# Attention scores as two 64-row, 256-column products on two row groups

## The chip, the core and the metric

The kernel runs on one core of one Trainium2 chip. The metric is the device time of one execution in microseconds; before the change the median of 3 runs is 187.02 us (186.5 to 188.18). The engines are TensorE (PE; its weight loads have a row of their own, PEld), VectorE (DVE), ScalarE (ACT), GpSimd (POOL) and SyncE (SP). Each runs its own program in order, and they meet at semaphores.

## The reference

Two layers of gated cross attention, each followed by a feed-forward part, over x of 2 x 512 x 128. The change touches only the first layer's attention: 16 heads of 8 columns, 32 keys for each of the two batch rows.

```python
q = (x @ Wq + bq).reshape(B, N, NUM_HEADS, HEAD_DIM)
k = (y @ Wk + bk).reshape(B, M, NUM_HEADS, HEAD_DIM)
v = (y @ Wv + bv).reshape(B, M, NUM_HEADS, HEAD_DIM)
scores = jnp.einsum('bnhd,bmhd->bhnm', q, k) * scale
attn = jax.nn.softmax(scores, axis=-1)
out = jnp.einsum('bhnm,bmhd->bnhd', attn, v).reshape(B, N, IMAGE_DIM)
h = jax.nn.relu(out @ W1 + b1)
return h @ W2 + b2
```

After it come a mixture of 8 experts with one expert for a token, an attention with ternary weights, and a feed-forward part with 4-bit weights and activations. They are not changed.

## The kernel before, in words

The 1024 tokens are 8 tiles of 128 (T = 8, HT = 4 for each batch row). The queries lie as qT, 128 model columns on the partitions and tokens along the free dimension. The keys lie as kbd, a block-diagonal matrix of 128 partitions and 16 heads x 32 keys = 512 columns: in a head's 32 columns only that head's 8 partitions are not zero. One product of a tile of qT with kbd (L694) so gives the scores of all heads, 128 tokens x 512. Heads 0 to 7 use partitions 0 to 63 and columns 0 to 255 alone, heads 8 to 15 the others.

All products here have fp32 operands. TensorE runs each as two instructions, each with its own load of 128 columns; a transpose of fp32 is one.

PSUM has 8 banks of 512 fp32 columns, each a tensor of its own (bank0 to bank7). What they hold in this stage: scores in banks 0 and 1 by turns, exT in 2 and 3 by turns, value products in 4 and 5 by turns, oT in 6 (first batch row) and 7 (second).

The order on each engine is written out by hand. TensorE, in iteration i of T + 4: scores of tile i (L694), the four transposes of the exponentials of tile i-2 (L708), the four value products of tile i-3 (L718), and the transpose of the normalised output of tile i-4 (L726). In iteration T + 1 two products of constants (keep_clock, L648) stand ahead of the transposes, in T + 3 three more. ScalarE, in iteration i of T + 2: copy of the scores of tile i out of PSUM (into the tile h1T), exponential of tile i-1 (L420), copy of exT of tile i-2. All copies are recorded at L387, the helper evac. After the loop ScalarE copies oT of the first batch row, runs L433 for a weight quantisation that VectorE goes on with (L1167), and copies oT of the second. VectorE takes the row maxima of the scores (L1137) and normalises the outputs (reciprocal L1152, product L1153); POOL subtracts the maxima (L312).

Waits that the change touches: the transposes of tile t wait for the copy of exT of tile t-2 (semaphore exT_ready at t-1), the value products of tile t for its own copy. Scores of tile i wait for the copy of scores i-2. The transposes at L726 wait for nothing but their input. After the loop TensorE runs three more products of constants and then the first feed-forward product (L736, into banks 0 to 3).

Of the kernel before, what the change touches and what calls it, by code (L numbers as in the profile page):

```python
# [12 lines left out]
F32 = mybir.dt.float32  # L13
# [7 lines left out]
P = 128  # L21
B, N, D = 2, 512, 128
M, DC = 32, 96
T = B * N // P
HT = T // B
H, DH = 16, 8
# [61 lines left out]
def build(nc, x, pk_a, pk_c, pk_h, pk_l, pk_f, moe_w1x, moe_w2, out):  # L88
# [7 lines left out]
    with ExitStack() as ctx:  # L96
# [17 lines left out]
        def C(name, rows=P):  # L114
            return pc[0:rows, PK_C[name]]
# [7 lines left out]
        ident = C("ident")  # L123
# [7 lines left out]
        kT, kbd, vx = sb("kT", [P, B * M]), sb("kbd", [P, B, H, M]), sb("vx", [P, B, NC, VW])  # L131
        qT, mx = sb("qT", [P, B * N]), sb("mx", [P, 2, H])
        sd, ex, exT = sb("sd", [P, 2, H, M]), sb("ex", [P, 2, H * M]), sb("exT", [P, 2, H * M])
        rd, oN, oT = sb("rd", [P, 2, NC, HC]), sb("oN", [P, T, D]), sb("oT", [P, B * N])
        h1T = sb("h1T", [P, B, 2, N])
        scores = h1T[:, 0].rearrange("p c (h m) -> p c h m", m=M)
# [73 lines left out]
        hd, hr, hq4 = (spare[:, 2 * I4 * n:2 * I4 * (n + 1)].rearrange("p (k n) -> p k n", k=2) for n in range(3))  # L210
        hqT = spare[:, 6 * I4:6 * I4 + 2 * IC * P].rearrange("p (k c n) -> p k c n", k=2, c=IC)

        bank = [ctx.enter_context(nc.psum_tensor(f"bank{i}", [P, 512], F32)) for i in range(8)]

        def score_pairs(b):

# [20 lines left out]
        s = {n: sem(n) for n in names}  # L237
# [143 lines left out]
        def _(act):  # L381
# [4 lines left out]
            def evac(dst, src):  # L386
                return nc.scalar.activation(dst, src, ACT.Copy)  # L387
# [3 lines left out]
            def half(ap, b):  # L391
                return ap[:, b * N:(b + 1) * N]
# [11 lines left out]
            for i in range(T + 2):  # L404
                if i < T:
                    k = i % 2
                    act.wait_ge(s["s_psum"], i + 1)
                    if i >= 2:
                        act.wait_ge(s["s_shifted"], i - 1)
                    evac(scores[:, k].rearrange("p h m -> p (h m)"), bank[k][:]).then_inc(s["s_copied"], 1)  # L410
                if i == 1:
                    normalised(1)
                if i == 2:
                    queries(1)
                if 1 <= i <= T:
                    t = i - 1
                    act.wait_ge(s["s_shifted"], t + 1)
                    if t >= 2:
                        act.wait_ge(s["exT_psum"], t - 1)
                    nc.scalar.activation(ex[:, t % 2, :], sd[:, t % 2].rearrange("p h m -> p (h m)"), ACT.Exp,  # L420
                                         scale=float(DH) ** -0.5).then_inc(s["exp_ready"], 1)
                if i >= 2:
                    t = i - 2
                    act.wait_ge(s["exT_psum"], t + 1)
                    if t >= 2:
                        act.wait_ge(s["o_psum"], t - 1)
                    evac(exT[:, t % 2, :], bank[2 + t % 2][:]).then_inc(s["exT_ready"], 1)
            for b in range(B):
                act.wait_ge(s["oT_psum"], HT * (b + 1))
                evac(half(oT, b), bank[6 + b][:]).then_inc(s["oT_ready"], 1)  # L430
                if b == 0:
                    act.wait_ge(s["w4_over"], 1)
                    nc.scalar.activation(wab[:], wv[:], ACT.Abs, scale=2.0 ** 22).then_inc(s["w4_abs"], 1)  # L433
# [162 lines left out]
            for i in range(T + 2):  # L596
# [16 lines left out]
                if i >= 2:  # L613
                    t = i - 2
# [7 lines left out]
        def _(pe):  # L622
# [16 lines left out]
            def tok(ap, t):  # L639
                return ap[:, t * P:(t + 1) * P]  # L640

            def half(ap, b):
                return ap[:, b * N:(b + 1) * N]
# [34 lines left out]
            for b in range(B):  # L678
                nc.tensor.matmul(bank[1][:, b * P:(b + 1) * P], A("ctx4", DC)[:, b * P:(b + 1) * P], A("Wv", DC), start=True, stop=False)
                mm = nc.tensor.matmul(bank[1][:, b * P:(b + 1) * P], C("ones", 1), A("bv", 1), start=False, stop=True)  # L680
# [3 lines left out]
            for i in range(T + 4):  # L684
                if i == 2:
                    transpose_half(0, 2, 1)
                if i == 1:
                    pe.wait_ge(s["kv_ready"], 1)
                if i < T:
                    pe.wait_ge(s["q_ready"], i // HT + 1)  # L690
                    pe.wait_ge(s["kbd_ready"], i // HT + 1)
                    if i >= 2:
                        pe.wait_ge(s["s_copied"], i - 1)
                    nc.tensor.matmul(bank[i % 2][:], tok(qT, i), kbd[:, i // HT].rearrange("p h m -> p (h m)"),  # L694
                                     start=True, stop=True).then_inc(s["s_psum"], 1)
                if i == 2:
                    queries(1)
                if i == T + 1:
                    pe.wait_ge(d_h, 16)
                    pe.wait_ge(s["s_copied"], T)  # L700
                    keep_clock(2, 0)
                if 2 <= i <= T + 1:
                    t = i - 2
                    pe.wait_ge(s["exp_ready"], t + 1)
                    if t >= 2:
                        pe.wait_ge(s["exT_ready"], t - 1)
                    for c in range(NC):
                        mm = nc.tensor.transpose(bank[2 + t % 2][:, c * P:(c + 1) * P], tok(ex[:, t % 2], c), ident)  # L708
                    mm.then_inc(s["exT_psum"], 1)
                if 3 <= i <= T + 2:  # L710
                    t = i - 3
                    pe.wait_ge(s["exT_ready"], t + 1)
                    if t < 2:
                        pe.wait_ge(s["q_ready"], B)
                    else:
                        pe.wait_ge(s["o_ready"], t - 1)
                    for c in range(NC):
                        mm = nc.tensor.matmul(bank[4 + t % 2][:, c * VW:(c + 1) * VW], tok(exT[:, t % 2], c), vx[:, t // HT, c, :],  # L718
                                              start=True, stop=True)
                    mm.then_inc(s["o_psum"], 1)  # L720
                if i == T + 3:
                    keep_clock(3, 0)
                if i >= 4:
                    t = i - 4
                    pe.wait_ge(s["o_ready"], t + 1)
                    nc.tensor.transpose(tok(bank[6 + t // HT], t % HT), oN[:, t, :], ident).then_inc(s["oT_psum"], 1)  # L726

            pe.wait_ge(s["s_copied"], T)
            pe.wait_ge(s["exT_ready"], T)
# [3 lines left out]
            for b in range(B):  # L733
                pe.wait_ge(s["oT_ready"], b + 1)
                for c in range(2):
                    nc.tensor.matmul(bank[2 * b + c][:], A("W1")[:, c * P:(c + 1) * P], half(oT, b),  # L736
                                     start=True, stop=True).then_inc(s["ff_hidden_psum"], 1)
            pe.wait_ge(s["o_ready"], T)
            gmax(1, DC, am[:, 0:1], 7)
            for b in range(B):  # L740
                pe.wait_ge(s["ff_hidden_ready"], 2 * b + 2)
                for j in range(HT):
                    o = bank[4 + b][:, j * D:(j + 1) * D]
                    for c in range(2):
                        mm = nc.tensor.matmul(o, tok(h1T[:, b, c], j), A("W2")[:, c * D:(c + 1) * D], start=(c == 0), stop=(c == 1))
# [4 lines left out]
            for c in range(IC):  # L750
                n = min(P, I4 - c * P)
                mm = nc.tensor.transpose(bank[2][0:n, c * P:(c + 1) * P], wq4[:, PK_F["down"]][:, c * P:c * P + n], ident)
# [3 lines left out]
            for b, name in enumerate(("gate", "up")):  # L756
                pe.wait_ge(s["var_ready"], B + b + 1)
                for c in range(IC):
                    n = min(P, I4 - c * P)
                    mm = nc.tensor.transpose(bank[4 + b][:, c * P:c * P + n], wq4[0:n, PK_F[name]][:, c * D:(c + 1) * D], ident[0:n, 0:n])  # L760
# [5 lines left out]
            for t in range(T):  # L766
                pe.wait_ge(s["xnT_ready"], B + t // HT + 1)
                o = bank[0][:, t * E:(t + 1) * E]
                mm = nc.tensor.matmul(o, tok(xnT, t), A("wg"), start=True, stop=True)
# [7 lines left out]
            for t in range(T):  # L777
                mm = nc.tensor.matmul(bank[2][0:E, 0:1], oh[:, t, :], HF("ones")[:, 0:1], start=(t == 0), stop=(t == T - 1))
            mm.then_inc(s["counts_psum"], 1)
            nc.tensor.matmul(rank, HF("tri"), oh[:], start=True, stop=False)  # L780
            for t in range(T - 1):
                rest = T - 1 - t
                nc.tensor.matmul(rank[:, t + 1:T, :], HF("ones"), oh[:, t:t + 1, :].broadcast_to([P, rest, E]),
                                 start=False, stop=False)
# [3 lines left out]
                             stop=True).then_inc(s["slots_psum"], 1)  # L788
# [12 lines left out]
            for t in range(T):  # L801
                pe.wait_ge(s["row_hot_ready"], t + 1)
                mm = nc.tensor.matmul(bank[4][:, 0:2 * SLOT_TILES], row_hot[:, t, :], tile_hot[:, t].rearrange("p a s -> p (a s)"),
                                      start=(t == 0), stop=(t == T - 1))
            mm.then_inc(s["tok_psum"], 1)
            for j in range(PD):
                for t in range(T):
                    pe.wait_ge(s[("slot_hot_ready", "slot1_hot_ready")[j]], t + 1)
                    mm = nc.tensor.matmul(bank[(6, 3)[j]][:, 0:P], xn[:, t, :], slot_hot[j][:, t, :], start=(t == 0), stop=(t == T - 1))  # L809
# [105 lines left out]
            for b in range(B):  # L915
                pe.wait_ge(s["text_ready"], b + 1)
                for j in range(HT):
                    mm = nc.tensor.matmul(score_pairs(b)[:, j], tok(fT, b * HT + j), kA[:, :, b * M:(b + 1) * M], start=True, stop=True)
# [3 lines left out]
            for b in range(B):  # L922
                pe.wait_ge(s["attn_ready"], b + 1)
                for j in range(HT):
                    mm = nc.tensor.transpose(bank[2 + b][0:M, j * P:(j + 1) * P], at[:, b * HT + j, 0, :], ident)
                mm.then_inc(s["atT_psum"], 1)
            keep_clock(2, 4)
            for b in range(B):
                pe.wait_ge(s["atT_ready"], b + 1)
                for j in range(HT):  # L930
                    mm = nc.tensor.matmul(bank[6 + b][:, j * M:(j + 1) * M], tok(half(atT[0:M], b), j), k01[:, b, :], start=True, stop=True)
# [4 lines left out]
            for b in range(B):  # L936
                pe.wait_ge(s["attn_ready"], B + b + 1)
                for j in range(HT):
                    mm = nc.tensor.transpose(bank[2 + b][0:2 * M, j * P:(j + 1) * P], at[:, b * HT + j].rearrange("p r m -> p (r m)"), ident)
# [11 lines left out]
            for b in range(B):  # L951
                pe.wait_ge(s["cat_q"], (1, 3)[b])
                for c in range(FC):
# [3 lines left out]
                    if n >= 4:  # L957
                        pe.wait_ge(s["f1_ready"], n - 3)
                    nc.tensor.matmul(bank[n % 4 + 2][:], f1[:, 0, c * P:(c + 1) * P], half(tq, b), start=True,
                                     stop=True).then_inc(s["f1_psum"], 1)  # L960
                if b == 0:
                    pe.wait_ge(s["cat_q"], 2)
                    for c in range(FC):
                        mm = nc.tensor.matmul(bank[0][:, c * B:(c + 1) * B], f1[:, 1, c * P:(c + 1) * P], aq[:], start=True, stop=True)
# [4 lines left out]
            for b in range(B):  # L969
                pe.wait_ge(s["hid_q"], FC * (b + 1))  # L970
                for j in range(HT):
                    for c in range(FC):
                        mm = nc.tensor.matmul(bank[b][:, j * D:(j + 1) * D], tok(hq[:, c, b], j), f2[:, c, :],
                                              start=(c == 0), stop=(c == FC - 1))
# [751 lines left out]
```

## Time and profile before

| | |
|---|---|
| median of 3 runs | 187.02 us |
| lowest, highest | 186.5, 188.18 us |
| the profiled execution | 187.47 us |
| its span, first to last instruction | 185.7 us |
| busy in that span: PE, PEld, DVE, ACT, POOL | 159.5, 112.8, 136.2, 87.5, 68.7 us |
| attention stage (first query product to L736) | 10.8 to 36.3 us |
| mean granted TensorE clock | 0.953 of full |

Times in the rows are counted from the span's start. Matmuls are pipelined: a row's duration holds the way through the array, so where rows follow one another it is the distance of their starts, or the chain of waits, that shows what one costs. The ends of matmuls are modelled. An engine's busy share is an average over stages with different limits.

### The profile page before, as it was taken

How to read it: one execution, taken by the hardware profiler on the slowest of the kernel's cores; microseconds unless marked ns; L12 is line 12 of the kernel's file. 1: busy time of each engine (PE TensorE's matmuls, PEld its weight loads, DVE VectorE, ACT ScalarE, POOL GpSimd, SP SyncE). 2: the span in 40 equal slices, each digit the busy share in tenths (PEclk: the TensorE clock that was granted, in tenths of full speed). 3: DMA queues.
4: the chain of work that ended last, by engine and by line, in shares of the span. 5: the costliest groups of instructions: out<-in, count | busy, mean ns of one | idle time of the engine just before them, and what ended most of it. 6: DMA issues, size and time to landing. Idle time of an engine off the chain costs nothing.

```text
span 185.7 us, 3278 instructions
## 1 busy us (share of the span) xinstructions
PE 159.5 (86%) x1004; PEld 112.8 (61%) x1004; DVE 136.2 (73%) x456; ACT 87.5 (47%) x218; POOL 68.7 (37%) x74
## 2 busy tenths in 40 slices
PE   7799999999879989999899668899687759777674
PEld 5554677767639989999699334563235226445453
DVE  0682488989877278886645982655989898999982
ACT  3025876686744233433310461412697458474642
POOL 0224464002105737877713220000000456986650
PEclk9969999999965799999999987999999999999999
DMA  6999500000306568776221000000000000000001
GB/s 176 387 353 312 144 0 2 2 4 0 113 0 166 179 173 217 178 223 193 78 86 44 0 2 0 0 4 0 2 0 0 0 0 2 4 0 28 0 28 57
DMA packets 10160, 14.65 MB, mean 79 GB/s; under 512 B 928, under 2 KB 6176, under 8 KB 10016
## 3 DMA queue, kind: packets, MB, share of 16 engines
q1 hardware_dynamic: 9232, 12.44, 22.2%
q0 software_dynamic: 768, 1.57, 3.2%
q10 hardware_dynamic: 144, 0.43, 0.9%
q8 instruction: 8, 0.13, 0.3%
q14 instruction: 8, 0.07, 0.1%
HBM read 12.15 MB, written 2.29 MB: 78 GB/s over the span
## 4 chain that ended last, share of the span: by engine, by line
PE 48%; DVE 32%; issue 7%; DMA 5%; POOL 4%; ACT 3%; DVEq 0%; POOLq 0%
PE bank L835 5%; PE bank L824 5%; PE bank L648 4%; PE bank L718 4%; PE bank L809 3%; PE bank L872 3%; DVE st L1068 3%; DVE w1t L1606 3%; PE bank L694 3%; DMA xg<-x_tokens,idx 3%; DVE sd L1644 2%; DMA xs<-in_x 2%; DVE hmax L1497 2%; PE bank L736 2%; PE bank L708 2%
## 5 line engine op out<-in xcount | busy, mean ns | idle before, releaser
L648 PE MATMUL bank<-ph 128*128 128x512 f16 x125 | 33.2, 397 | 1.2 <-DVE xup L1127 0.9
L301 POOL TENSOR_TENSOR rs<-ve,mhalf 128x4 f32<-128x4 f32 x8 | 8.3, 1032 | 62.4 <-DVE ve L1075 62.3
L648 PEld LDWEIGHTS bank<-ph 128*128 128x128 f16 x125 | 12.2, 103 | 13.6 <-issue 2.5
L317 POOL DMA_INDIRECT xg<-x_tokens,idx x13 | 14.3, 1102 | 14.1 <-DVE idx L1271 10.4
L835 PE MATMUL bank<-w,hT 128*128 x120 | 16.2, 278 | 1.4 <-issue 1.3
L824 PE MATMUL bank<-xgT,w1t 128*128 128x128 f32 x120 | 16.2, 278 | 0.0
L835 PEld LDWEIGHTS bank<-w,hT 128*128 128x128 f32 x120 | 14.6, 192 | 2.2 <-issue 2.2
L1300 DVE TENSOR_SCALAR hT<-bank,w1t 128x128 f32<-128x128 f32 x30 | 9.1, 344 | 8.6 <-PE bank L824 8.6
L387 ACT ACTIVATE xgT<-bank 128x128 f32<-128x128 f32 x15 | 4.2, 277 | 22.7 <-PE bank L816 17.7
L824 PEld LDWEIGHTS bank<-xgT,w1t 128*128 128x128 f32 x120 | 14.6, 192 | 0.1
L330 POOL DMA_INDIRECT y_tokens<-xg,tok_of x11 | 11.9, 1081 | 6.2 <-PE bank L816 3.0
L312 POOL TENSOR_TENSOR sd<-h1T,mx 128x512 f32<-128x512 f32 x8 | 9.3, 1170 | 10.3 <-DVE mx L1137 10.3
L1068 DVE BATCH_NORM_STATS2 st<-xs 128x6 f32<-128x128 f32 x32 | 7.2, 281 | 5.2 <-DMA xs<-in_x 5.0
L1137 DVE TENSOR_REDUCE mx<-h1T 128x16 f32<-128x512 f32 x8 | 5.5, 684 | 6.7 <-ACT h1T L387 6.7
L495 ACT ACTIVATE hT<-bank,w1t 128x128 f32<-128x128 f32 x30 | 9.3, 365 | 1.9 <-PE bank L824 1.9
L387 ACT ACTIVATE h1T<-bank 128x512 f32<-128x512 f32 (+1 forms) x12 | 6.3, 525 | 7.7 <-PE bank L694 4.0
L450 ACT ACTIVATE xn<-xs,negm 128x128 f32<-128x128 f32 x10 | 3.3, 390 | 13.0 <-DVE negm L1085 13.0
L694 PE MATMUL bank<-kbd,qT 128*128 128x512 f32 x16 | 8.8, 643 | 0.0
L376 POOL TENSOR_TENSOR w1t<-sd,w1t 128x352 f32<-128x352 f32 (+1 forms) x7 | 6.7, 960 | 5.2 <-ACT w1t L559 4.7
L665 PE MATMUL bank<-blank 128*128 128x256 f16 x44 | 7.3, 337 | 1.0 <-POOL blank L296 1.0
L718 PE MATMUL bank<-vx,exT 128*128 128x36 f32 x64 | 8.1, 273 | 0.0
L1010 PEld LDWEIGHTS bank<-wdT,w1t 128*128 128x128 f32 (+1 forms) x48 | 6.1, 190 | 2.9 <-ACT w1t L387 2.4
(285 smaller groups left out, 383.7 us busy)
## 6 DMA issues: line engine op xcount, KB each, us to landing
w1t<-in_moe_w1x SPq DMA_DIRECT2D x15, 322.0 KB, 3.5
pl<-in_pk_l SPq DMA_DIRECT2D x1, 1284.5 KB, 8.4
pf<-in_pk_f SPq DMA_DIRECT2D x1, 560.0 KB, 9.4
xs<-in_x SPq DMA_DIRECT2D x2, 256.0 KB, 4.4
y_tokens<-blank SPq DMA_DIRECT2D x1, 512.0 KB, 10.5
x_tokens<-xn SPq DMA_DIRECT2D x2, 256.0 KB, 2.2
h1T<-y_tokens SPq DMA_DIRECT2D x2, 256.0 KB, 3.8
pa<-in_pk_a ACTq DMA_DIRECT2D x1, 420.0 KB, 3.5
```

What stands on the lines that cost most here:

```text
L312: nc.gpsimd.tensor_tensor(sd[:, k], scores[:, k], spread(mx[:, k, :], M), ALU.subtract).then_inc(s["s_shifted"], 1)
L317: nc.gpsimd.indirect_dma_start(out=xg[:, t, :], out_offset=None, in_=x_tokens, in_offset=bass.IndirectOffsetOnAxis(ap=idx[:, t:t + 1], axi ...
L330: nc.gpsimd.indirect_dma_start(out=y_tokens, out_offset=bass.IndirectOffsetOnAxis(ap=tok_of[:, t:t + 1], axis=0), in_=xg[:, t, :], in_offs ...
L387: return nc.scalar.activation(dst, src, ACT.Copy)
L495: nc.scalar.activation(hT[:, t % 2, c, :], bank[t % 2][:, c * P:(c + 1) * P], ACT.Relu, bias=w1t[:, t, HID + D + c:HID + D + c + 1]).then_ ...
L648: nc.tensor.matmul(bank[k][:].rearrange("p (a b) -> p a b", b=P), HF("ones"), HF("ones").unsqueeze(1).broadcast_to([P, 4, P]), start=True, ...
L694: nc.tensor.matmul(bank[i % 2][:], tok(qT, i), kbd[:, i // HT].rearrange("p h m -> p (h m)"), start=True, stop=True).then_inc(s["s_psum"], 1)
L718: mm = nc.tensor.matmul(bank[4 + t % 2][:, c * VW:(c + 1) * VW], tok(exT[:, t % 2], c), vx[:, t // HT, c, :], start=True, stop=True)
L824: mm = nc.tensor.matmul(out[:, c * P:(c + 1) * P], w1t[:, t, c * P:(c + 1) * P], xgT[:, t, :], start=True, stop=True)
L835: mm = nc.tensor.matmul(bank[2 + t % 2][:, 0:D], hT[:, t % 2, c, :], w2[:, bass.ds(e, 1), c, :].rearrange("p a d -> p (a d)"), start=(c == ...
L1068: v.bn_stats(st[:, t, :], xs[:, t, :]).then_inc(s["bn_done"], 1)
L1300: v.tensor_scalar(hT[:, t % 2, c, :], bank[4 + t % 2][:, c * P:(c + 1) * P], w1t[:, t, HID + D + c:HID + D + c + 1], 0.0, ALU.add, ALU.max ...
```

## The change

The scores of a tile are computed as two products: partitions 0 to 63 with the 256 columns of heads 0 to 7, and partitions 64 to 127 with the 256 columns of heads 8 to 15. Each half writes its own bank. The eight banks become one tensor so that one ScalarE instruction can copy out of two neighbouring banks. Two tiles of scores by turns now hold four banks: 6 and 7 for even tiles, 0 and 1 for odd ones. To make room, exT has one bank (2) in place of two, and oT has one (3) in place of two. So the transposes of tile t wait for the copy of exT of tile t-1, ScalarE copies the first batch row's oT inside its loop, in iteration T behind the copy of exT, and the transpose of tile 4's output waits for that copy.

```diff
-        bank = [ctx.enter_context(nc.psum_tensor(f"bank{i}", [P, 512], F32)) for i in range(8)]
+        psum = ctx.enter_context(nc.psum_tensor("psum", [P, 8, 512], F32))
+        bank = [psum[:, i] for i in range(8)]
+
+        def score_banks(k):
+
+            return psum[:, 6 * (1 - k):6 * (1 - k) + 2, 0:H * M // 2]
...
# ScalarE
-                    evac(scores[:, k].rearrange("p h m -> p (h m)"), bank[k][:]).then_inc(s["s_copied"], 1)
+                    evac(scores[:, k].rearrange("p (g h) m -> p g (h m)", g=2), score_banks(k)).then_inc(s["s_copied"], 1)
...
-                    evac(exT[:, t % 2, :], bank[2 + t % 2][:]).then_inc(s["exT_ready"], 1)
-            for b in range(B):
-                act.wait_ge(s["oT_psum"], HT * (b + 1))
-                evac(half(oT, b), bank[6 + b][:]).then_inc(s["oT_ready"], 1)
+                    evac(exT[:, t % 2, :], bank[2][:]).then_inc(s["exT_ready"], 1)
+                if i == T:
+                    act.wait_ge(s["oT_psum"], HT)
+                    evac(half(oT, 0), bank[3][:]).then_inc(s["oT_ready"], 1)
+            for b in range(B):
+                if b == 1:
+                    act.wait_ge(s["oT_psum"], HT * B)
+                    evac(half(oT, b), bank[3][:]).then_inc(s["oT_ready"], 1)
...
# TensorE
-                    nc.tensor.matmul(bank[i % 2][:], tok(qT, i), kbd[:, i // HT].rearrange("p h m -> p (h m)"),
-                                     start=True, stop=True).then_inc(s["s_psum"], 1)
+                    for g in range(2):
+                        rows, heads = slice(g * P // 2, (g + 1) * P // 2), slice(g * H // 2, (g + 1) * H // 2)
+                        mm = nc.tensor.matmul(score_banks(i % 2)[:, g], tok(qT[rows], i),
+                                              kbd[rows, i // HT, heads].rearrange("p h m -> p (h m)"), start=True, stop=True)
+                    mm.then_inc(s["s_psum"], 1)
...
-                    if t >= 2:
-                        pe.wait_ge(s["exT_ready"], t - 1)
+                    if t >= 1:
+                        pe.wait_ge(s["exT_ready"], t)
                     for c in range(NC):
-                        mm = nc.tensor.transpose(bank[2 + t % 2][:, c * P:(c + 1) * P], tok(ex[:, t % 2], c), ident)
+                        mm = nc.tensor.transpose(bank[2][:, c * P:(c + 1) * P], tok(ex[:, t % 2], c), ident)
...
-                    nc.tensor.transpose(tok(bank[6 + t // HT], t % HT), oN[:, t, :], ident).then_inc(s["oT_psum"], 1)
+                    if t == HT:
+                        pe.wait_ge(s["oT_ready"], 1)
+                    nc.tensor.transpose(tok(bank[3], t % HT), oN[:, t, :], ident).then_inc(s["oT_psum"], 1)
```

## Rows read from the trace of the kernel before

**Rows 1.** The page, part 4: the chain that ended last, by engine.
```profile
PE 48%; DVE 32%; issue 7%; DMA 5%; POOL 4%; ACT 3%; DVEq 0%; POOLq 0%
```

**Rows 2.** The chain of waits in 25 to 30 us, one tile: start, duration (us), what.
```profile
25.96 0.86 PE bank L694 x2
26.82 0.44 PE bank L708 x4
27.26 0.82 PE bank L718 x8
28.08 0.14 PE bank L726
```

**Rows 3.** Busy time by stretch: length, busy us by engine, granted clock, DMA.
```profile
11.10:14.50 3.40, 3.40 (x8) 1.23 (x7) 2.27 (x10) 0.69 (x1) 0.84 (x1) 0.50 1.06 369
16.00:23.00 7.00, 6.89 (x36) 3.94 (x34) 2.98 (x7) 5.85 (x12) 4.15 (x4) 1.00 0.73 202
23.55:30.31 6.76, 6.76 (x48) 5.17 (x46) 5.81 (x13) 4.86 (x10) 4.12 (x3) 1.00 0.00 0
```

**Rows 4.** Timeline (start, us, engine, line), 9 to 11 us; last, the chain.
```profile
9.53 0.48 PE L680 MATMUL bank<-pa,pc 1*128 1x128 f32 x2
9.94 0.49 PE L679 MATMUL bank<-pa 96*128 96x128 f32 x2
10.36 0.48 PE L680 MATMUL bank<-pa,pc 1*128 1x128 f32 x2
...
62.99 0.89 PE bank L824 x8
```

**Rows 5.** Timeline, front of the stage (and L387 with 352 columns, at 49.71).
```profile
15.07 0.60 ACT L387 ACTIVATE h1T<-bank 128x512 f32<-128x512 f32 x1 [1.78 <-PE bank L694]
17.55 0.63 ACT L420 ACTIVATE ex<-sd 128x512 f32<-128x512 f32 x1 [0.53 <-POOL sd L312]
19.65 0.60 ACT L387 ACTIVATE exT<-bank 128x512 f32<-128x512 f32 x1
19.81 0.42 PEld L708 LDWEIGHTS bank<-pc,ex 128*128 128x128 f32 x4 [0.89 <-ACT ex L420]
20.30 1.08 PE L718 MATMUL bank<-vx,exT 128*128 128x36 f32 x8
...
49.71 0.47 ACT L387 ACTIVATE wgT<-bank 128x352 f32<-128x352 f32 x1
```

**Rows 6.** Timeline, 23 to 27 us: the fifth subtraction and what follows it.
```profile
23.75 2.02 POOL L312 TENSOR_TENSOR sd<-h1T,mx 128x512 f32<-128x512 f32 x1 [1.17 <-DVE mx L1137]
26.34 0.58 ACT L387 ACTIVATE exT<-bank 128x512 f32<-128x512 f32 x1
26.66 0.60 PE L708 MATMUL bank<-pc,ex 128*128 128x128 f32 x4
```

**Rows 7.** Timeline, end of the stage.
```profile
31.59 0.63 ACT L420 ACTIVATE ex<-sd 128x512 f32<-128x512 f32 x1 [0.87 <-POOL sd L312]
31.68 0.31 PE L726 MATMUL bank<-pc,oN 128*128 128x128 f32 x1
32.13 0.58 ACT L387 ACTIVATE exT<-bank 128x512 f32<-128x512 f32 x1
32.27 0.66 PE L708 MATMUL bank<-pc,ex 128*128 128x128 f32 x4
32.77 1.07 PE L718 MATMUL bank<-vx,exT 128*128 128x36 f32 x8
33.46 0.59 ACT L387 ACTIVATE oT<-bank 128x512 f32<-128x512 f32 x1
33.82 0.98 PE L718 MATMUL bank<-vx,exT 128*128 128x36 f32 x8
36.29 0.59 PE L736 MATMUL bank<-oT,pa 128*128 128x512 f32 x1
```

**Rows 8.** Timeline after the stage: VectorE's wait for the first feed-forward part.
```profile
41.89 0.75 DVE L1200 SCALAR_TENSOR_TENSOR xs<-bank,tg,xs 128x512 f32<-128x512 f32 x1 [0.69 <-PE bank L745]
```

## The prediction

> **What bounds the kernel now.** I began with the page: TensorE is busy for 86% of the span and holds 48% of the chain that ended last [rows 1]. That average covers stages with different limits, so I went to the stage that the change touches, the first attention (10.8 to 36.3 us), with four views. The chain of waits, in order of time, shows its second half: there the chain never leaves TensorE. Tile after tile it runs the scores (L694, 0.86 us), the transposes of the exponentials (L708, 0.44), the products with the values (L718, 0.82) and one output transpose (L726, 0.14): 2.26 us a tile [rows 2]. The reader is to see that nothing is waited for: TensorE's own work is the period, at the full granted clock (1.00) [rows 3]. The timeline shows the two ends. At the front the clock is granted at 0.50 and ScalarE waits for the first scores; from the first exponential (17.55) to the third evacuation ScalarE then runs back to back [rows 3, 5]. At the end the last tile decides: its exponential (31.59, after 0.87 of waiting for POOL), transposes (32.27), value products (33.82), and L736 from 36.29 [rows 7]. What comes after hangs on it in one line: L736, and through it VectorE's L1200, which had idled 0.69 us for TensorE [rows 8]. So what the stage loses the kernel loses; no load is waited for there.
>
> I call the steps of tile t S (scores), h (their evacuation, L387), sd (L312), e (L420), X (transposes), x (evacuation of exT, L387), A (value products), O (output transpose).
>
> **The change part by part.**
>
> *S itself.* A 512-column product is two instructions of 0.43 us (0.86 for both [rows 2]). The new S is four of half the columns, so 0.215 each. With no overlap it is 0.86 again; if both passes of one half ran beside both passes of the other it is 0.43. No row shows two row groups at once. I take 0.645: the rows keep program order (pass 1 and 2 of the lower half, then of the upper), two passes of one half need the same rows, so only the middle two can lie side by side. Gain 0.215 a tile, ends 0 and 0.43.
>
> *Going from 128 rows to 64 and back.* The trace has a stretch where products of 96 rows (L679) and of one row (L680) alternate at full clock: a pair starts every 0.41 us (9.53, 9.94, 10.36) [rows 4]. Eight such instructions of 128 rows in a row take 0.89, so 0.22 a pair [rows 4]. Each change of height cost 0.19 us. S stands between O and X, both of 128 rows, so it pays this twice: 0.38 a tile. Below, nothing, if 64 rows count as the same kind of product as 128; above, 0.19 more, if the step from the lower half to the upper counts too. I take 0.38, as 128-row products stand on both sides.
>
> The Trainium skill, TensorEngine Tiling (Array Packing), section Key Properties, says that a change of tiling mode drains the engine, while a change of tile alone does not. By that rule the price is paid twice a tile and not three times, the value taken; the 0.41 us pairs agree with the first half of it, and no row here shows the second. It speaks against the change. The same section says that separate tiles load and multiply in parallel, and TensorE: Matmul & The Clock Gate, Part 3, has 3.07x for four products of 32 rows; that alone would make S 0.43 us and, with the switches kept and X(4) then held by x(3), the sum about +1.3. No row shows it.
>
> So TensorE's period becomes 2.26 - 0.215 + 0.38 = 2.43, +0.165 a tile.
>
> *One bank for exT.* X(t) now waits for x(t-1), where it waited for x(t-2). Queued behind X are A(t-1), which needs x(t-1) anyway, O and the next S. So the loss is X's own 0.44 us where X used to run under x. That is so at X(1): it ran from 19.81 beside x(0), 19.65 to 20.24, and A(0) began at 20.30 [rows 5]. Later x(t-1) ends before X(t) would start, but for x(3), 26.34 to 26.94: it is late since sd(4) took 2.02 us [rows 6]. X(4) comes 0.2 later by my period, and so is covered.
>
> *h from two banks.* The same 512 columns, 0.60 us [rows 5]. Below: no change. Above: as two evacuations; 352 columns take 0.47 [rows 5], so 0.13 for 160 columns, 0.39 for 256, twice that 0.78: +0.18, once, on the way to e(7). I take none: it stays one instruction.
>
> *One bank for oT.* Here is the price. O(4) now waits until ScalarE has evacuated the first half of oT, and ScalarE has that evacuation behind e(7) and x(6). In the rows e(7) starts at 31.59 and x(6) at 32.13; another evacuation starts some 0.5 later and lasts 0.59 [rows 7]. So it ends at 31.59 + 0.54 + 0.50 + 0.59 = 33.22, and O(4), which ran at 31.68, comes at about 33.25: +1.57. Behind O(4) on TensorE stand two clock products (L648) and X(7), which began 0.59 after O(4) and had itself waited for e(7) until 32.27; they keep the distance. X(7) moves to 33.84. A(6), which followed X(7) after 0.50, now finds x(6) done and follows after 0.44. The sum for A(7), O(7) and L736 is +1.5. (33.82 and 36.29 are the rows that move [rows 7].) Without that cover in front (A(5) and O(4) done by 31.8) TensorE stands idle for more than a microsecond.
>
> On ScalarE the moved evacuation comes ahead of x(7), which is late anyway, and of L433, which VectorE's L1167 waits for; both move with TensorE, and VectorE's 0.69 us of idle time ahead of L1200 [rows 8] stays. No DMA and nothing on SP's or POOL's queue is moved; POOL's sd waits for the same things as before.
>
> *The sum.* Front: S(0) saves 0.2, and ScalarE's back-to-back stretch moves up with it. X(1) behind x(0): +0.44. S(4): 0.19 for the switch ahead of it, less 0.215. So h(4) comes at -0.2 + 0.44 + 0.19 - 0.215 = +0.2. Three periods to S(7): 3 x 0.165 = +0.5. So e(7) comes 0.7 later, and with the end's 1.5 that is +2.2 us. The profiled execution took 187.47 for a span of 185.7, 1.8 around it; its span would become 187.9. It lay 0.45 above the median of the runs shown, 187.02; on that median the forecast is **189.2 us**.
>
> **The rivals.**
>
> *Halves side by side, no price for the switch* (not slower). Then S is 0.43 and S(0) saves some 0.45: h(4) at -0.45 + 0.44 - 0.43 = -0.4. From there the new wait decides, at X(4): x(3) hangs on the long sd(4), moves up only the same 0.4, and ends at 26.5, so X(4) gains 0.1 on 26.66 [rows 6]. With S(7)'s own 0.43 e(7) comes 0.55 earlier. The end's wait stays: +1.5 - 0.55 = +0.95, 188.0 us, within 1%. It decides where S costs under 0.5 us with its switches. For it: nothing but that the rows name different halves. Against: rows 4.
>
> *No overlap at all.* S is 0.86 as now, with 0.38 on top: h(4) at 0.44 + 0.19 = +0.63, three periods of +0.38, e(7) at +1.8, in all +3.3: 190.3 us. For it: every matmul row here starts after the one before it.
>
> *The change of half drains too.* Another 0.19 in each S: h(4) at +1.0, periods of +0.57, e(7) +2.7, in all +4.2: 191.2 us.
>
> *The granted clock falls.* TensorE now idles, and half of its rows do in S. The clock had been 0.50 (1.2 of 2.4 GHz) in 11.1 to 14.5, after a stretch of waits, and 1.00 in the full periods [rows 3]. One period at the lower level costs another 2.26 us: 191.5. Against it: the loads for X(1) waited 0.89 us on ScalarE [rows 5], and the clock of that stretch was 1.00 [rows 3].
>
> *Faster by more than 1%.* It would need the first rival's S and an end without the wait of O(4). The order of the two programs gives no way around that wait; I keep a small chance for a clock that rises earlier at the front or in a later stretch.
>
> **How the numbers follow.** Forecast 0.42; halves side by side 0.22; no overlap 0.17; every change drains 0.06; clock falls 0.07; faster 0.06. About 1% is what a measurement of this kernel can tell from no change: 185.2 to 188.9 us. The forecast lies just past it, so a quarter of its chance (0.10) goes to "same" with the first rival: same 0.32, slower 0.62, faster 0.06. The range runs from a little under the first rival to the far side of the fourth: 187.8 to 191.1; it leaves out the faster case, the clock, half of "every change drains" and a little of the first rival.
>
> **What would show it.** S: four matmul rows a tile, the third starting with the second (overlap) or 0.21 later (none). Switch: the load after O starting 0.2 us after O's matmul instead of beside it. X(1): starting when x(0) ends, about 20.1. Period: S(5) to S(7) at 2.43 apart. End: the first oT evacuation between x(6) and x(7), and O(4) idle until it ends, over 1 us. Stage: L736 at about 38.5 in place of 36.29. If O(4) does not idle, or L736 starts before 37.2, the prediction is wrong; if the period is under 2.26 with O(4) idle, only the size of S was.

## The result, and the profile after

The changed kernel is slower by 0.77%: ratio of its executions to those of the kernel before 1.0077, 95% interval 1.0051 to 1.0102, medians of 20 runs each 187.43 and 186.37 us. On 186.37 the ratio is +1.43 us; the medians, which are of all runs, differ by 1.06. The profiled execution has a span of 186.4 us, against 185.7. The ratios leave out slow executions, of the changed kernel four of 20 (189.8 to 192.76 us, mean granted clock 0.928 to 0.955), and in the profiles of two experiments below (e2, e3) the clock falls to 0.50 at TensorE's long wait at the end of the stage, so that of these two only what lies ahead of the fall is used.

In the page TensorE is busy less than before (159.5 us then) and the span is longer; the busy totals of the other engines hardly move.

```profile
span 186.4 us, 3312 instructions
PE 157.9 (85%) x1020; PEld 112.5 (60%) x1020; DVE 135.9 (73%) x456; ACT 87.4 (47%) x218; POOL 68.6 (37%) x74
```

The timeline of TensorE from one output transpose to the next transposes in the changed kernel (start, duration, engine, line; the scores are L705 now, the transposes L720, the value products L730, the output transpose L740). The scores are looked at in two cuts, so that two of their four matmuls stand in each row.

```profile
23.36 0.31 PE L740 MATMUL psum<-pc,oN 128*128 128x128 f32 x1
23.59 0.18 PEld L705 LDWEIGHTS psum<-kbd,qT 64*128 64x128 f32 x1
23.59 0.49 PE L705 MATMUL psum<-kbd,qT 64*128 64x256 f32 x2
...
23.91 0.38 PE L705 MATMUL psum<-kbd,qT 64*128 64x256 f32 x2
24.23 0.33 PE L720 MATMUL psum<-pc,ex 128*128 128x128 f32 x1
```

The output transpose and the load behind it in the kernel before:

```profile
25.66 0.31 PE L726 MATMUL bank<-pc,oN 128*128 128x128 f32 x1
25.66 0.34 PEld L694 LDWEIGHTS bank<-kbd,qT 128*128 128x128 f32 x2
```

Two matmuls of 64 rows start together at 23.59 and end within 0.49 us, two more at 23.91. So the four passes of the two halves lie side by side in pairs; which passes make a pair the rows do not name. The output transpose starts at 23.36, its stream of 128 columns ends some 0.11 us later, and the first load of the scores starts only at 23.59; before the change that load started with the transpose (25.66), and the scores followed it after 0.14 [rows 2].

The end of the stage in the changed kernel's timeline, the rows that answer to [rows 7], and TensorE's wait for exT of tile 3, which answers to [rows 6]:

```profile
26.15 0.58 ACT L392 ACTIVATE exT<-psum 128x512 f32<-128x512 f32 x1
26.87 0.63 PE L720 MATMUL psum<-pc,ex 128*128 128x128 f32 x4 [0.40 <-ACT exT L392]
...
31.61 0.63 ACT L425 ACTIVATE ex<-sd 128x512 f32<-128x512 f32 x1 [0.88 <-POOL sd L317]
32.15 0.58 ACT L392 ACTIVATE exT<-psum 128x512 f32<-128x512 f32 x1
32.63 0.59 ACT L392 ACTIVATE oT<-psum 128x512 f32<-128x512 f32 x1
33.36 0.30 PE L740 MATMUL psum<-pc,oN 128*128 128x128 f32 x1 [1.04 <-ACT oT L392]
33.93 0.60 PE L720 MATMUL psum<-pc,ex 128*128 128x128 f32 x4
35.32 0.98 PE L730 MATMUL psum<-vx,exT 128*128 128x36 f32 x8
37.79 2.74 PE L750 MATMUL psum<-oT,pa 128*128 128x512 f32 x6
```

The last exponential starts where it did (31.61, before 31.59). Behind it stand the copy of exT and then the copy of oT, and the fifth output transpose, which ran at 31.68, waits 1.04 us for that and runs at 33.36. The first feed-forward product, L736 before and L750 now, moves from 36.29 to 37.79: +1.5 us.

The span grew by 0.7 only. The chain of waits of both kernels has the difference further on, in the products that gather tokens for the experts (L809 before, L823 now), and the windows show the clock of that stretch (the third number from the end of their rows). First the kernel before:

```profile
56.50 6.50 PE bank L809 x32
...
52.03:62.29 10.26, 9.29 (x60) 7.80 (x61) 6.29 (x38) 3.98 (x11) 3.71 (x4) 0.50 0.45 131
```

and the changed one:

```profile
58.34 5.60 PE psum L823 x32
...
52.03:62.27 10.24, 9.50 (x57) 6.36 (x56) 7.54 (x43) 4.25 (x13) 2.36 (x2) 0.50 0.29 84
```

In both the clock is granted at 0.50 in the same stretch. Work that arrives there later lies less in it: these products start 1.84 us later than before and end 0.94 later, so 0.9 us came back. That is so in this pair of profiles; the beginning and the end of the stretch differ from profile to profile (its end lies between 57.4 and 66.6 us in the experiments). Over many executions the difference is +1.43 us by the ratio and 1.06 by the medians; the stage's own, +1.35 below, lies between.

### The profile page after: what moved, and what is told of

It reads as the page before. It is cut to its first block, busy times and chain, and to the rows that moved or that the text cites. A ratio compares the mean times of both kernels' runs of the same rounds, so it can differ in the third digit from the quotient of the medians.

```text
span 186.4 us, 3312 instructions
## 1 busy us (share of the span) xinstructions
PE 157.9 (85%) x1020; PEld 112.5 (60%) x1020; DVE 135.9 (73%) x456; ACT 87.4 (47%) x218; POOL 68.6 (37%) x74
## 4 chain that ended last, share of the span: by engine, by line
PE 43%; DVE 32%; issue 9%; POOL 6%; DMA 5%; ACT 4%; DVEq 0%; POOLq 0%; ACTq 0%
PE psum L657 5%; PE psum L849 5%; PE psum L838 5%; PE psum L886 3%; DVE st L1082 3%; PE psum L823 3%; POOL sd L317 3%; DVE w1t L1620 3%; DMA xg<-x_tokens,idx 3%; DVE sd L1658 2%; DMA xs<-in_x 2%; DVE hmax L1511 2%; PE psum L750 2%; DVE ham L1133 2%; DVE exT L1611 1%
## 5 line engine op out<-in xcount | busy, mean ns | idle before, releaser
L657 PE MATMUL psum<-ph 128*128 128x512 f16 x125 | 33.9, 404 | 1.2 <-DVE xup L1141 0.9
L657 PEld LDWEIGHTS psum<-ph 128*128 128x128 f16 x125 | 12.3, 105 | 14.2 <-issue 3.5
L849 PE MATMUL psum<-w,hT 128*128 x120 | 16.2, 278 | 1.3 <-issue 1.3
L838 PE MATMUL psum<-xgT,w1t 128*128 128x128 f32 x120 | 16.2, 278 | 0.0
L849 PEld LDWEIGHTS psum<-w,hT 128*128 128x128 f32 x120 | 14.6, 192 | 2.1 <-issue 2.0
L1314 DVE TENSOR_SCALAR hT<-psum,w1t 128x128 f32<-128x128 f32 x30 | 9.1, 344 | 7.7 <-PE psum L838 7.7
L838 PEld LDWEIGHTS psum<-xgT,w1t 128*128 128x128 f32 x120 | 14.6, 192 | 0.1
L504 ACT ACTIVATE hT<-psum,w1t 128x128 f32<-128x128 f32 x30 | 9.3, 366 | 1.8 <-PE psum L838 1.8
L674 PE MATMUL psum<-blank 128*128 128x256 f16 x44 | 7.3, 336 | 1.0 <-POOL blank L301 1.0
L730 PE MATMUL psum<-vx,exT 128*128 128x36 f32 x64 | 7.8, 269 | 0.0
```

What stands on the lines that cost most here:

```text
L504: nc.scalar.activation(hT[:, t % 2, c, :], bank[t % 2][:, c * P:(c + 1) * P], ACT.Relu, bias=w1t[:, t, HID + D + c:HID + D + c + 1]).then_ ...
L657: nc.tensor.matmul(bank[k][:].rearrange("p (a b) -> p a b", b=P), HF("ones"), HF("ones").unsqueeze(1).broadcast_to([P, 4, P]), start=True, ...
L838: mm = nc.tensor.matmul(out[:, c * P:(c + 1) * P], w1t[:, t, c * P:(c + 1) * P], xgT[:, t, :], start=True, stop=True)
L849: mm = nc.tensor.matmul(bank[2 + t % 2][:, 0:D], hT[:, t % 2, c, :], w2[:, bass.ds(e, 1), c, :].rearrange("p a d -> p (a d)"), start=(c == ...
L1314: v.tensor_scalar(hT[:, t % 2, c, :], bank[4 + t % 2][:, c * P:(c + 1) * P], w1t[:, t, HID + D + c:HID + D + c + 1], 0.0, ALU.add, ALU.max ...
```

## The experiments

Kernels start the stage at different times and, at the front, at different clocks. So I measure the stage in pieces: from the first copy of the queries (L400 before) to the first copy of scores; from there to the fifth; from that to the last exponential; and from that to the first feed-forward product. All starts are from the timelines, and the pieces are in us.

| kernel | ratio to before | queries to first scores | to fifth | to last exponential | to feed-forward | fifth to sixth scores |
|---|---|---|---|---|---|---|
| before | 1 | 2.46 (clock 0.50) | 7.28 | 9.24 | 4.70 | 2.26 |
| the change | 1.0077 [1.0051, 1.0102] | 1.96 (clock 0.50) | 7.45 | 9.44 | 6.18 | 2.17 |
| e1, oT copied first | 1.0017 [0.9979, 1.0054] | 1.49 (clock 1.00) | 7.44 | 9.45 | 5.15 | 2.18 |
| e2, full rows | 1.0133 [1.0084, 1.0182] | 1.91 (1.00) | 7.74 | 9.67 | clock fell | 2.26 |
| e3, one bank for oT alone | 1.0025 [0.9965, 1.0085] | 1.90 (1.00) | 7.29 | 9.24 | clock fell | 2.25 |
| e4, one bank for exT alone | 1.0093 [1.004, 1.0146] | 2.85 (0.50) | 8.11 (part at 0.50) | 9.68 | 5.15 | 2.26 |
| e5, halves in banks of their own | 0.9911 [0.9866, 0.9956] | 1.49 (1.00) | 6.99 | 9.01 | 4.69 | 2.18 |
| e6, two changes of height | 1.0083 [1.0043, 1.0123] | 1.90 (1.00) | 7.68 | 10.01 | 4.69 | 2.51 |
| e7, its control | 1.0004 [0.9959, 1.0049] | 1.90 (1.00) | 7.28 | 9.43 | 4.70 | 2.31 |

For the change the pieces add up to -0.50 + 0.17 + 0.20 + 1.48 = +1.35 us.

For the experiments my theory was A: the wait of the fifth output transpose makes the loss, and changes of height use up most of what the overlap gains. The rival was B: the half products or their copy from two banks cost the time.

**e1: oT copied ahead of the last exponential.** The changed kernel with one block moved.

```diff
+                if i == T:
+                    act.wait_ge(s["oT_psum"], HT)
+                    evac(half(oT, 0), bank[3][:]).then_inc(s["oT_ready"], 1)
                 if 1 <= i <= T:
                     t = i - 1
                     act.wait_ge(s["s_shifted"], t + 1)
...
-                if i == T:
-                    act.wait_ge(s["oT_psum"], HT)
-                    evac(half(oT, 0), bank[3][:]).then_inc(s["oT_ready"], 1)
```

> The changed kernel with one thing moved: ScalarE copies the first half of oT ahead of the last exponential instead of behind it and the copy of exT that follows. Theory A (the loss is the wait of the fifth output transpose for that copy): the copy then falls into ScalarE's wait of 0.88 us for POOL, the transpose runs at about 32.2 instead of 33.36, L736 starts at about 36.3 instead of 37.8, and the kernel is 0.7 to 1.5 us faster than the changed one, within 0.4% of the kernel before. Theory B (the two half products or their two-bank copy cost the time): L736 stays at 37.8 and the time at +0.8% on the kernel before.

Measured: ratio 1.0017, where the changed kernel had 1.0077. The timeline of e1:

```profile
29.31 0.60 ACT L392 ACTIVATE oT<-psum 128x512 f32<-128x512 f32 x1
30.25 0.63 ACT L428 ACTIVATE ex<-sd 128x512 f32<-128x512 f32 x1 [0.34 <-POOL sd L317]
...
29.52 0.63 PE L720 MATMUL psum<-pc,ex 128*128 128x128 f32 x4 [0.25 <-ACT exT L392]
29.98 0.98 PE L730 MATMUL psum<-vx,exT 128*128 128x36 f32 x8
30.79 0.31 PE L740 MATMUL psum<-pc,oN 128*128 128x128 f32 x1
...
35.40 1.02 PE L750 MATMUL psum<-oT,pa 128*128 128x512 f32 x2
```

The copy takes the place of part of ScalarE's wait for POOL, the transpose follows its value products at once (30.79), and the piece behind the last exponential shrinks from 6.18 to 5.15 us: 1.03 us of the loss was that wait. Theory A stands, but the piece is not back at 4.70. The 0.45 left is in the first row of TensorE: the transposes of tile 6 wait for the copy of exT of tile 5. In e4 below the same wait alone makes this piece 0.45 longer.

**e2: both products with all 128 rows.** The same banks and waits, no change of height and no overlap.

```diff
-                        rows, heads = slice(g * P // 2, (g + 1) * P // 2), slice(g * H // 2, (g + 1) * H // 2)
-                        mm = nc.tensor.matmul(score_banks(i % 2)[:, g], tok(qT[rows], i),
-                                              kbd[rows, i // HT, heads].rearrange("p h m -> p (h m)"), start=True, stop=True)
+                        heads = slice(g * H // 2, (g + 1) * H // 2)
+                        mm = nc.tensor.matmul(score_banks(i % 2)[:, g], tok(qT, i),
+                                              kbd[:, i // HT, heads].rearrange("p h m -> p (h m)"), start=True, stop=True)
```

> The changed kernel, but both products of a tile use all 128 rows and 256 columns (the other half's rows of kbd are zero there); banks and waits as in the change. Theory A: no change of height, so no gap of 0.2 us ahead of and behind the scores, and no overlap, so four passes of 0.215: 0.86 for the scores, TensorE's period 2.26 where it is not waiting, against 2.18 in the changed kernel. First scores copied at 15.1 (14.7 in the change); L736 later than the changed kernel's 37.8 by 0.3 to 0.6, time +0.2 to +0.3% on the changed one, +1.0% on the kernel before. If heights cost nothing, the period is longer by the whole 0.43 that the overlap gained: 2.6.

Measured: 1.0133. The timeline of e2's TensorE:

```profile
22.88 0.31 PE L740 MATMUL psum<-pc,oN 128*128 128x128 f32 x1
23.03 1.03 PE L705 MATMUL psum<-kbd,qT 128*128 128x256 f32 x4
23.89 0.60 PE L720 MATMUL psum<-pc,ex 128*128 128x128 f32 x4
```

The scores follow the output transpose after 0.15, and the transposes follow the scores after 0.86: no gaps, no overlap, a period of 2.26. The first copy comes 0.42 later (1.91, where e1, with the changed kernel's scores, has 1.49 at the same clock), and against the changed kernel the next two pieces are 0.29 and 0.23 longer. So 64 rows gain 0.9 us with the banks as they are, more than the 0.3 to 0.6 that I had expected.

**e3 and e4: the lost banks alone, on the kernel before.** In e3 oT has one bank (6) and is copied in the loop:

```diff
+                if i == T:
+                    act.wait_ge(s["oT_psum"], HT)
+                    evac(half(oT, 0), bank[6][:]).then_inc(s["oT_ready"], 1)
...
+                    if t == HT:
+                        pe.wait_ge(s["oT_ready"], 1)
-                    nc.tensor.transpose(tok(bank[6 + t // HT], t % HT), oN[:, t, :], ident).then_inc(s["oT_psum"], 1)
+                    nc.tensor.transpose(tok(bank[6], t % HT), oN[:, t, :], ident).then_inc(s["oT_psum"], 1)
```

> The kernel before with one part of the change alone: oT in one bank, its first half copied behind the copy of exT of tile 6. Scores and exT as before. Theory A: the last exponential stays at 31.6, the fifth output transpose waits until about 33.3, L736 starts at 37.8 (+1.5), and the kernel is slower by about what the whole change costs, +0.5 to +0.8%; the stretch at the lower clock (52 to 62 us) ends at the same time as before and gives back part of the 1.5. Theory B: L736 at 36.3 to 36.5 and no change of the time.

Timeline of e3, then the window behind its long wait (the granted clock is the third number from the end):

```profile
30.51 0.63 ACT L420 ACTIVATE ex<-sd 128x512 f32<-128x512 f32 x1 [0.88 <-POOL sd L312]
...
31.53 0.59 ACT L387 ACTIVATE oT<-bank 128x512 f32<-128x512 f32 x1
32.26 0.30 PE L732 MATMUL bank<-pc,oN 128*128 128x128 f32 x1 [1.49 <-ACT oT L387]
...
32.85:39.68 6.83, 6.83 (x30) 5.41 (x29) 2.99 (x7) 2.22 (x3) 0.00 (x0) 0.50 0.00 0
```

Up to the last exponential every piece is that of the kernel before. The fifth output transpose then comes 1.75 us behind it (0.09 before), TensorE idles 1.49, and 0.6 us later the clock falls to 0.50. The ratio rests on three of thirteen executions (187.24, 187.44 and 189.72 us, the last being this one with its fall; the median of all is 191.22), and with its interval of 0.9965 to 1.0085 it cannot tell +0.8% from nothing. The wait itself is shown, its price in the kernel's time is not.

In e4 exT has one bank (2) and the transposes wait as in the change:

```diff
...
-                    if t >= 2:
-                        pe.wait_ge(s["exT_ready"], t - 1)
+                    if t >= 1:
+                        pe.wait_ge(s["exT_ready"], t)
...
```

> The kernel before with one part alone: exT in one bank, each tile's transposes wait for the copy of exT of the tile before. Theory A: the second tile's transposes go behind the first copy (+0.4 us), the fifth's wait for the late copy at 26.9 (+0.3), and the seventh's for the copy at 30.7 (+0.45, hidden, as the last exponential comes later anyway). The last exponential and L736 come 0.4 to 0.8 later, time +0.2 to +0.4%. Rival: the waits lie beside other work and the time is the same within 0.2%.

Measured: 1.0093, about as much as the whole change, and over what I expected; the medians of all its runs and of those beside it, 187.62 and 186.88, differ by 0.4%, the upper end of what I expected. The timeline of e4's TensorE has three waits for exT:

```profile
21.81 0.63 PE L708 MATMUL bank<-pc,ex 128*128 128x128 f32 x4 [0.58 <-ACT exT L387]
...
28.94 0.63 PE L708 MATMUL bank<-pc,ex 128*128 128x128 f32 x4 [0.24 <-ACT exT L387]
...
33.17 0.63 PE L708 MATMUL bank<-pc,ex 128*128 128x128 f32 x4 [0.39 <-ACT exT L387]
```

They are the second, fifth and seventh tile's. The fifth's makes the piece to the last exponential 0.44 longer, the seventh's, which I had called hidden, the last piece 0.45. The front, at the lower clock here, is better read from e1 and e5: 7.44 against 6.99, so 0.45 for the second tile. These two differ in the banks of scores and oT as well, but the wait that differs in this piece is the one of the second tile's transposes, 0.87 us for the copy of exT in e1, 0.29 for their own exponential in e5. Together 1.34 us.

**e5: the halves with banks of their own.** Tile 1's scores use banks 0 and 1, all others 6 and 7, each waiting for the copy of the scores that lay there; exT is back in banks 2 and 3, oT in 0 and 6, and the products of constants in the loop go to bank 1.

```diff
...
+        def score_banks(i):
+
+            first = 0 if i == 1 else 6
+            return psum[:, first:first + 2, 0:H * M // 2]
...
                     if i >= 2:
-                        pe.wait_ge(s["s_copied"], i - 1)
+                        pe.wait_ge(s["s_copied"], 1 if i == 2 else i)
...
-                    nc.tensor.transpose(tok(bank[6 + t // HT], t % HT), oN[:, t, :], ident).then_inc(s["oT_psum"], 1)
+                    if t == HT:
+                        pe.wait_ge(s["s_copied"], T)
+                    nc.tensor.transpose(tok(bank[(0, 6)[t // HT]], t % HT), oN[:, t, :], ident).then_inc(s["oT_psum"], 1)
```

> The two half products without the lost banks: scores of the second tile in banks 0 and 1, of all others in 6 and 7 (each then waits for the copy of the tile before, long done), exT in banks 2 and 3 by turns and oT in two banks, with the waits and ScalarE's order of the kernel before. Theory A (the halves gain 0.35 us at the front and 0.08 a tile, the lost banks cost the rest): first scores copied 0.35 us sooner, period 2.18 us, last exponential 0.6 to 0.8 us earlier against the start of the stage, from it to L736 4.7 us as before; time 0.3 to 0.5% under the kernel before, 1.0 to 1.3% under the changed one. Theory B (the halves or their copy from two banks cost time): not below the kernel before.

Measured: 0.9911, faster than the kernel before by 0.4 to 1.3%. The pieces make 0.94 us of that, 0.5%, the upper end of what I expected (the front set against the 1.90 of e3 and e7 at the same clock); the rest of the 0.9% lies within the interval and is not explained. One period in the chain of waits of e5 (scores L702, transposes L717, value products L727, output transpose L737), which answers to [rows 2]:

```profile
22.30 0.63 PE psum L702 x4
22.93 0.59 PE psum L717 x4
23.52 0.82 PE psum L727 x8
24.33 0.14 PE psum L737
24.47 0.63 PE psum L702 x4
```

0.63 + 0.59 + 0.82 + 0.14 = 2.18. Before, the scores held the chain for 0.86 and the transposes for 0.44. Both streams together now take 0.43, so 0.20 of the 0.63 is the change of height ahead of them and 0.15 of the 0.59 the one behind them. No waits are left on the chain, and the last piece is 4.69 as before. Theory B has fallen.

**e6 and e7: the change of height by itself.** The kernel before with one product of zeros behind each tile's scores, 2 columns wide; e6 gives it 64 rows, e7 128.

```diff
+                    nc.tensor.matmul(bank[7][:, 0:2], zeros[0:P // 2, 0:P], zeros[0:P // 2, 0:2], start=True, stop=True)
```

> The kernel before with one product of 64 rows and 2 columns of zeros behind each tile's scores, so two changes of height a tile and nothing else. Theory A (a change of height costs 0.2 us): TensorE's period 2.6 to 2.7 instead of 2.26, fifth scores' copy to last exponential 10.3 to 10.5 us instead of 9.24, time +0.6 to +1.0% on the kernel before. Rival (the gap in the changed kernel comes from its loads, not from the height): as the next kernel.

> The control: the same small product with all 128 rows, no change of height. Both theories: one more load of 128 columns and 2 columns of work, the period longer by 0.05 to 0.15 us, time within 0.3% of the kernel before.

Measured: e6 1.0083, e7 1.0004. The chain of waits of e6 (the small product is L696, scores L694, transposes L709):

```profile
23.36 0.86 PE bank L694 x2
24.22 0.11 PE bank L696
24.33 0.59 PE bank L709 x4
24.91 0.82 PE bank L719 x8
25.73 0.14 PE bank L727
25.88 0.86 PE bank L694 x2
```

and of e7:

```profile
22.69 0.86 PE bank L694 x2
23.55 0.00 PE bank L696
23.55 0.50 PE bank L709 x4
24.05 0.82 PE bank L719 x8
24.86 0.14 PE bank L727
25.01 0.86 PE bank L694 x2
```

The same product with 64 rows costs 0.11 where it costs nothing with 128, and the transposes behind it 0.59 in place of 0.50. Two changes of height cost 0.20 a tile here (2.51 - 2.31), less than I expected, perhaps because the load of the small fp16 product is short. In e6's timeline the two scores' streams end at 25.71 + 2 x 0.43 = 26.57, that load, 0.09 us, starts at 26.66, and the transposes' first load 0.1 later, behind the product.

```profile
25.71 1.02 PE L694 MATMUL bank<-kbd,qT 128*128 128x512 f32 x2
26.66 0.09 PEld L696 LDWEIGHTS bank<-blank 64*128 64x128 f16 x1 [0.76 <-issue]
26.77 0.42 PEld L709 LDWEIGHTS bank<-pc,ex 128*128 128x128 f32 x4
```

In e7 the same load starts at 25.28, with the second of the two scores' matmuls (24.84 + 0.43), and lies under it:

```profile
24.84 1.02 PE L694 MATMUL bank<-kbd,qT 128*128 128x512 f32 x2
25.28 0.10 PEld L696 LDWEIGHTS bank<-blank 128*128 128x128 f16 x1 [0.24 <-issue]
```

So a change of height holds back the next weight load until the stream ahead has run out and some 0.1 us more, and that load then lies open. The price differs with what is loaded: in e5 it is 0.20 ahead of the fp32 scores, 0.15 ahead of the transposes.

## Why the prediction was right or wrong

The direction was right, its size too big: I forecast +2.2 us and more than 1% (62%); it is +1.43 us, 0.77%, in the class "within 1%" to which I gave 32%. 187.43 lies just under my range of 187.8 to 191.1; that range was laid on a median of 187.02, where the median beside it is 186.37; on 187.02 the ratio gives 188.5, inside the range. Two errors met there: by the pieces the faster scores brought the last exponential 1.27 us ahead of my forecast, and a wait that I had put at nothing, X(4)'s, took 0.44 of that back.

- *The end's wait, +1.5.* Right in place and size: the transpose at 33.36 (I wrote 33.25), the piece behind the last exponential +1.48. e1 shows it by moving one copy, and in e3, with this bank alone, O(4) comes 1.75 us behind the exponential, as in the change. e1 also shows that 0.45 of those 1.48 would remain without it, by X(6)'s wait below.
- *Scores at 0.645 us.* This is the step that failed. I argued that only the middle two of four passes can lie side by side, since the rows keep program order. They run as two pairs, 0.32 us from start to start with the first pair's load included, 0.43 in all, the low end of my bounds. That made the front 0.5 us sooner (partly at the clock of 0.50; 0.42 at full clock, e2 against e1) in place of 0.2, and TensorE's period 2.17 in place of 2.43. The Trainium skill, TensorEngine Tiling (Array Packing), Key Properties, says that separate tiles load and multiply in parallel; the two rows of L705 agree.
- *The change of height, 0.38 a tile.* Right: 0.20 + 0.15 = 0.35, and once ahead of the scores and once behind, not between the halves. e6 against e7 shows that height is the cause. The same section of the Trainium skill says that a change of mode drains and a change of tile does not; e6 against e7 agrees with the first, the halves side by side with the second.
- *One bank for exT.* Right at X(1), 0.44 forecast and 0.45 measured. Wrong after that, for two reasons. With a period of 2.43 I had X(4) come too late to wait; at 2.17 it waited 0.40 us, and that took back what the faster scores had gained: the last exponential came 0.13 us sooner against the queries (18.85 us behind their first copy, before 18.98), where I forecast 0.7 later. And I overlooked X(6): before the change it ran beside the copy of tile 5's exT, and it is a second wait at the end, hidden in the change behind oT's but worth 0.45 in e1 and e4.
- *The copy from two banks.* 0.59 to 0.60 us, no change, as taken.
- *The rivals.* "Halves side by side" was right on the overlap and wrong on the price of the switch; its 188.0 is nearest to the result laid on my base, 187.02 x 1.0077 = 188.5, but without the price of the switch, so in part by luck. The sum that I worked out with S at 0.43, the switches kept and X(4) held by x(3), about +1.3, has these three steps as the runs show them and comes closest to the pieces' +1.35; I had given it no chance of its own. "No overlap" and "every change drains" are out. "The granted clock falls" is seen in the profiles of e2 and e3, at the place of the long wait; no profile of the changed kernel shows it there.

In sum, from e5, e1 and the change: 64 rows gain 1.02 us (0.50 at the front, 0.29 and 0.23 in the next two pieces), one bank for exT costs 1.34, one for oT another 1.03: +1.35, as the pieces show. These are steps from one kernel to the next, so that they add up proves little. What bears them out is that e2 has the same 0.29 and 0.23, and e4 the same 0.44 and 0.45, each from another kernel.

## What to carry to other kernels

Splitting a product by row groups halves its stream even for fp32, but between products of 128 rows it pays twice for the change of height; here 0.43 us of gain a tile became 0.08. The larger question is what the extra PSUM banks are taken from: list every wait that a lost buffer adds and where the copy that ends it stands in its engine's program, since one copy behind the wrong instruction cost as much (1.03 us) as all the products gained (1.02). With the banks found elsewhere (e5) the same products made the kernel faster than before, 0.9911.

## What the runs showed of the hardware that I had not expected

Both passes of two fp32 products on different row groups run side by side: starts at 23.59 and 23.91 for four matmuls. A change of height costs about 0.1 us of waiting plus the next weight load, which no longer lies under the stream ahead: 0.20 us ahead of an fp32 product, 0.15 ahead of transposes, 0.11 for a small fp16 product with its load. And a wait of 1.49 us of TensorE in e3 was followed, 0.6 us after its end, by a granted clock of 0.50 (1.2 of 2.4 GHz) for 6.8 us; in e2 the clock fell to 0.50 for 10.2 us already 0.3 us into a wait of 1.03, while in the profile of the changed kernel a wait of 1.04 at the same place brought no fall. So the length of this wait alone does not decide; what does was not tried.
